# Low parts of tiles 10 to 15 by GpSimd inside block 0, their high parts one iteration sooner

## The diff under test

GpSimd, which had only the norm's scalars, a few constants and the issues of transfers, subtracts for tiles 10 to 15, one tile for each instruction, behind its issues of block 2's adjacency loads, which stay behind block 0's gate adds as before. VectorE keeps pairs 2, 3 and 4 of `h_lo`. ScalarE makes the high parts of the pairs 5, 6 and 7 in iterations 1, 2 and 3 where it made them in 2, 3 and 4.

```diff
-    DVE_LO = [2, 3, 4, 5, 6, 7]
+    DVE_LO = [2, 3, 4]
+    POOL_LO = [10, 11, 12, 13, 14, 15]
...
-    H_LO_AT = {1: 3, 2: 4, 4: 5, 5: 6, 6: 7}
-    H_HI_AT = {0: 4, 2: 5, 3: 6, 4: 7}
+    H_LO_AT = {1: 3, 2: 4}
+    H_HI_AT = {0: 4, 1: 5, 2: 6, 3: 7}
...
             if t in PE_LO:
                 eng.wait_ge(h_lo_by_act, PE_LO.index(t) + 1)
+            elif t in POOL_LO:
+                eng.wait_ge(h_lo_by_pool, POOL_LO.index(t) + 1)
             else:
                 eng.wait_ge(h_lo_by_dve, DVE_LO.index(t // 2) + 1)
...
+            def low_part_of_h(t):
+                pool.wait_ge(h_hi_ready, H_HI_ORDER.index(t // 2) + 1)
+                nc.gpsimd.tensor_tensor(h_lo[:, t, 0:H], h_full[:, t, :], h_hi[:, t, 0:H],
+                                        ALU.subtract).then_inc(h_lo_by_pool, 1)
...
             for b in range(Q):
-                if b + 1 < Q:
+                if b + 1 < Q and b != 1:
                     for g in range(G):
                         load_adj(b + 1, g)
                 for g in range(DVE_GATED[b] // GROUP, G):
                     add_gate(b, g)
+                if b == 0:
+                    for g in range(G):
+                        load_adj(2, g)
+                    for t in POOL_LO:
+                        low_part_of_h(t)
```

More of the change, by code:

```diff
@@ L168, in gnn_layer @@
         h_lo_by_dve = sem("h_lo_by_dve")
+        h_lo_by_pool = sem("h_lo_by_pool")
         h_lo_summed = sem("h_lo_summed")
```

## The computation

```python
h = jnp.maximum(_layernorm(x, axis=-1), 0.0)
s_src = jnp.einsum('bnh,h->bn', h, attn_w_src)
s_dst = jnp.einsum('bnh,h->bn', h, attn_w_dst)
scores = s_src[:, :, None] + s_dst[:, None, :] + attn_b[0]
scores = leaky_relu(scores, 0.2)
adj = adjacency_matrix.astype(float32) + eye(N)
scores = where(adj == 0, -inf, scores)
attn = softmax(scores, axis=-1)
out = x + einsum('bij,bjh->bih', attn, h)
```

## The kernel as it stood

| | before |
|---|---|
| time, median of 3 (lowest to highest) | 227.04 us (227.02 to 227.19) |
| the profiled execution's own time | 226.78 us |
| its span on the slowest core | 225.0 us (cores 222.5 to 225.0) |
| PE busy | 204.6 us (91%) |
| DVE busy | 170.2 us (76%) |
| ACT busy | 141.2 us (63%) |
| POOL busy | 34.3 us (15%) |
| mean granted TensorE clock, slowest core | 1.000 |

### Its profile

One profiled execution on the slowest core, in us unless ns is written; L12 is line 12 of the kernel. 1 busy time (PEld: TensorE's weight loads), 2 busy tenths in 40 slices (PEclk: granted clock), 3 DMA queues, 4 the chain that ended last, 5 costly groups with the idle time before them and its releaser, 6 DMA issues.

```text
span 225.0 us, 4482 instructions; the slowest of 8 cores (222.5 to 225.0 us)
## 1 busy us (share of the span) xinstructions
PE 204.6 (91%) x1717; PEld 119.4 (53%) x1717; DVE 170.2 (76%) x307; ACT 141.2 (63%) x207; POOL 34.3 (15%) x60
## 2 busy tenths in 40 slices
PE   0579977899899897999999999999999999999993
PEld 0369953354555453555555555555655555555551
DVE  0787899899999969999994589999639696552005
ACT  3397869489999948497975477799416275441000
POOL 2477500530000009000000510000006000000000
PEclk9999999999999999999999999999999999999999
DMA  5987999999940008989900297200006941000005
GB/s 124 271 325 141 165 164 161 161 194 169 149 86 4 0 3 114 164 151 174 219 26 3 36 166 173 93 3 0 0 3 93 172 138 69 3 0 3 0 0 186
DMA packets 12905, 23.09 MB, mean 103 GB/s; under 512 B 979, under 2 KB 6611, under 8 KB 12884
## 3 DMA queue, kind: packets, MB, share of 16 engines
q0 software_dynamic: 8112, 14.16, 41.0%
q1 hardware_dynamic: 4624, 8.65, 12.0%
q10 hardware_dynamic: 148, 0.01, 0.0%
HBM read 21.24 MB, written 4.19 MB: 113 GB/s over the span
## 4 chain that ended last, share of the span: by engine, by line
PE 61%; DVE 2%; ACT 2%; issue 1%; DVEq 0%
PE acc L822 18%; PE acc L823 18%; PE acc L821 18%; PE acc_rest L834 2%; PE acc_rest L838 2%; PE acc_rest L836 2%; ACT prob L428 1%; DVE h_lo L529 1%; DVEq L80 0%; PE turn_ps L792 0%; DVE score L635 0%; ACT h_hi L374 0%; DVE gated L617 0%; PE turn_ps L798 0%; DVE x_sb L665 0%
## 5 line engine op out<-in xcount | busy, mean ns | idle before, releaser
L821 PE MATMUL acc<-h_hi,prob_hi 128*128 128x460 f16 x256 | 91.3, 357 | 0.9 <-DVE prob_lo L642 0.9
L823 PE MATMUL acc<-h_hi,prob_lo 128*128 128x460 f16 x256 | 91.4, 357 | 0.0
L822 PE MATMUL acc<-h_lo,prob_hi 128*128 128x460 f16 x256 | 91.4, 357 | 0.0
L428 ACT ACTIVATE prob<-score,dots 128x512 f32<-128x512 f32 x64 | 43.2, 713 | 20.3 <-DVE score L635 20.3
L649 DVE SCALAR_TENSOR_TENSOR prob_lo<-prob,prob_hi 128x1024 f16<-128x1024 f32 x30 | 36.6, 1220 | 11.5 <-ACT prob_hi L443 11.5
L443 ACT ACTIVATE prob_hi<-prob 128x1024 f16<-128x1024 f32 x30 | 31.7, 1057 | 16.8 <-PE acc L823 14.7
L823 PEld LDWEIGHTS acc<-h_hi,prob_lo 128*128 128x128 f16 x256 | 24.8, 97 | 25.0
L821 PEld LDWEIGHTS acc<-h_hi,prob_hi 128*128 128x128 f16 x256 | 24.7, 97 | 20.0 <-DVE prob_lo L642 1.4
L822 PEld LDWEIGHTS acc<-h_lo,prob_hi 128*128 128x128 f16 x256 | 24.8, 97 | 18.6
L316 POOL DMA_DIRECT2D mask<-gate_row x11 | 14.4, 1797 | 128.2 <-ACT gate_row L417 128.2
L635 DVE SCALAR_TENSOR_TENSOR score<-s_row,d_steep,mask 128x512 f32<-128x512 f32 x44 | 31.0, 746 | 0.0
(11 more groups left out here) (72 smaller groups left out, 196.3 us busy)
## 6 DMA issues: line engine op xcount, KB each, us to landing
mask<-in_adj POOLq DMA_DIRECT2D x16, 512.0 KB, 15.7
mask<-gate_row POOLq DMA_DIRECT2D x11, 512.0 KB, 8.4
x_sb<-in_x SPq DMA_DIRECT2D x8, 512.0 KB, 10.3
out<-x_sb SPq DMA_DIRECT2D x16, 256.0 KB, 3.0
w_src_b<-in_w_src SPq DMA_DIRECT2D x1, 256.0 KB, 10.7
score<-in_w_dst ACTq DMA_DIRECT2D x1, 2.0 KB
score<-in_b ACTq DMA_DIRECT2D x1, 0.0 KB
w_sb<-in_w ACTq DMA_DIRECT2D x1, 4.0 KB, 6.9
```

The lines of the kernel that those rows point to most:

```text
L428: nc.scalar.activation(prob[:, q % 2, half, :], score[:, q % 2, half, :], ACT.Exp, bias=dots[:, j, 0:1]).then_inc(prob_ready, 1)
L821: nc.tensor.matmul(out_main, p_hi, hi[:, 0:MAIN], start=start, stop=False)
L822: nc.tensor.matmul(out_main, p_hi, lo[:, 0:MAIN], start=False, stop=False)
L823: last = nc.tensor.matmul(out_main, p_lo, hi[:, 0:MAIN], start=False, stop=stop)
```

## Timing with the edit

Run time went up by 0.87%.

The changed kernel takes 229.16 us (median of 4, 228.57 to 229.87) where the kernel before takes 227.12 us (median of 4, 227.02 to 227.50): ratio 1.0087, 95% interval 1.0063 to 1.0110. It is slower by about 2.0 us (by the interval 1.4 to 2.5 us). The profiled execution took 229.66 us, its slowest core (core 0) spans 227.9 us.

A forecast was written before the change was run, and what follows sets the result against it. TensorE was taken as the bound from unit 0 on; removing its 1.59 us wait, with nothing won at `s_row`, gave 227.04 - 1.6 = 225.4 us. Predicted: 225.5 us, range 224.5 to 227.4; faster 0.68, same 0.15, slower 0.17.

The forecast's parts named there:

- the sum: Whole kernel: 227.04 us less 1.6 us for TensorE's earlier start of block 1 gives 225.4 us.
- What bounds the kernel: TensorE from unit 0 on, idle in 70 to 136 us for only 0.42, 0.48 and 1.59 us.
- The size of the relief: At the start of block 1, TensorE about 1.6 us sooner, at some 90.8 us, and the gain should hold.
- the long wait: TensorE's 1.59 us idle ahead of unit 14, for pair 7's subtraction on VectorE; claimed to go.
- the 0.42 us wait: TensorE's shorter idle ended by a low part of h; claimed to go, but won nothing because of `s_row`.
- the wait for the row `s_row`: TensorE's wait for ScalarE at the turn of block 1's maximum, claimed to grow from 0.48 to about 0.9 us.
- GpSimd was taken as free: GpSimd idle in 65 to 75 us; 2 to 3 us per tile still finishes tiles 14 and 15 before 85.7 us.
- the strongest way to the other side: GpSimd and VectorE slow each other streaming tiles: VectorE loses 7 us, wins 3.66, about 228.5 us; slower given 0.17.
- The rival: The same slowing of VectorE by GpSimd's tile operations, time about 228.5 us; chance of slower 0.17.
- The earlier high parts: ScalarE's exponentials of iterations 1 to 3 pushed back about 1 us; VectorE waits a little for opened masks, paid from savings.

## Review

### Why the prediction was wrong

The forecast was 225.5 us (224.5 to 227.4), faster; the kernel took 229.16 us against 227.12 us, a ratio of 1.0087 (1.0063 to 1.0110). In short: GpSimd's subtractions were given no cost to VectorE in the sum, and they cost it 4.92 us.

**The main cause.** Each of the six 128x512 subtractions on GpSimd holds up one VectorE instruction by 0.50 to 0.96 us, 4.92 us in all, while VectorE is spared three subtractions of 1.22 us, 3.66 us. With these six left out of the changed kernel it took 225.07 us; with a memset of the same tiles in their place 225.16 us; with the six added to a kernel in which VectorE is spared nothing it took 232.34 us, 4.5 us more than the same kernel without them. What in the subtraction does it is less sure. The Trainium skill, in SBUF — State Buffer, "Who interferes with whom", says that a VectorE instruction with two inputs in SBUF contends with a GpSimd instruction that reads SBUF, and not with one that only writes it. The memset, which reads nothing and lengthened no VectorE instruction, agrees; but it is also shorter, 0.5 us against 1.5 us, and a longer one was not tried.

**What bounds the kernel: right.** In the kernel before, TensorE stood idle in 70 to 136 us for 0.42, 0.48 and 1.59 us only, and what ended 2.01 us of this was a low part of h (`h_lo`) from VectorE. In the changed kernel both of those waits are gone.

**The size of the relief: near, by a somewhat other path.** The prediction put it at 1.6 us at the start of block 1: the long wait goes, and what is won by the end of the 0.42 us wait is lost again to ScalarE, as the wait for the row `s_row` grows from 0.48 to about 0.9 us. Without the subtractions TensorE began block 1 2.00 us sooner than before, and the kernel took 225.07 us where the sum gave 225.4 us. Both waits for `h_lo` went, as said, and the gain held to the end; but the wait for `s_row` grew only to 0.54 us, and instead 0.34 us of waiting for VectorE's `s_lo` came ahead of unit 9.

**The step that failed: GpSimd was taken as free.** The prediction reasoned that GpSimd "does nothing in 65 to 75 us", so that even 2 to 3 us for a tile would be in time, and its sum, 227.04 - 1.6 us, has no term for what GpSimd's work does to VectorE. GpSimd's work was in time: no unit waited for a low part from GpSimd, whose last began at 74.0 us, while unit 14 started at 90.1 us. But the time that counted was VectorE's, which was busy 4.63 us of 65 to 70 us and 4.93 us of 70 to 75 us, and VectorE lost 4.92 us. The prediction named this as the strongest way to the other side: six operations of 1.5 us hold VectorE for 7 us, 3.66 us are won, and the time is 228.5 us. The mechanism was the right one, and subtractions in a row did follow each other in 1.5 us, but VectorE lost 4.92 us and not 7. That 228.5 us lies near the measured 229.16 us is luck: 227.04 + 7 - 3.66 is 230.4 us, and nothing was said on where the rest would go. The rival was given a chance of 0.17 though no row of the kernel before has a tile operation on GpSimd that could have spoken against it.

**When, not only how much.** VectorE loses 4.92 us and is spared 3.66 us, but the two sums do not meet at one place. All six delays come ahead of `s_lo`, the small tile that TensorE needs before unit 9, while the first of the three spared subtractions stood behind the `prob_lo` of unit 8. So TensorE waited 3.08 us for that `prob_lo`, then for `s_lo`, and was 4.89 us late at unit 9, practically the whole 4.92 us. From there it waited for nobody up to block 1 and so won back 3.2 us (the three waits in the kernel before, 2.49 us of idle time together, lay in this stretch; what the other 0.7 us was is not shown). More there was not to win, as TensorE no longer waited. It stayed 1.68 us behind to the end. On two of the eight cores the low granted clock (1.2 GHz) that set in with this idle time lasted about 7 us, and they lost 1.2 us more.

**The earlier high parts: the sign right, the weight missed.** They were said to cost VectorE "a little" wait for opened masks, paid from its savings. The wait was there, 0.53 us, but ahead of any saving; alone the earlier high parts started block 1 0.56 us late (227.81 us against 227.31 us, ratio 1.0020, 0.9994 to 1.0045). What the prediction did not see is that they also bring four subtractions, instead of two, ahead of unit 8, and all six, instead of four, ahead of unit 9. With the high parts back in their old iterations and all else as in the change, VectorE still lost 5.1 us, but only 3.28 us of it ahead of unit 9, which started 3.25 us late; the 3.2 us won back behind it cancelled this, and the kernel took 227.19 us against 227.07 us (ratio 1.0006, 0.9990 to 1.0022): neither gain nor loss. So with early high parts the contention costs 4.1 us (229.16 - 225.07; by the start of block 1 in the traces 3.68 us), and with the contention the early high parts cost 2.0 us (229.16 - 227.19; by the traces 1.65 us); the two act together, and a kernel with neither was not tried. For this last run 227.6 to 229.2 us had been expected, which was too high: it counted the two late delays, 1.79 us, which cost TensorE nothing.

### What to carry to other kernels

An idle GpSimd is not a place to put VectorE's work when VectorE is busy all the time: in this kernel six two-input tile operations of 128x512 cost VectorE 0.8 us each (4.92 / 6), against 0.6 us that each took off it (3.66 / 6). Weigh such a move by the time that the busy engine loses, and place it by when: a delay that comes ahead of the work that was spared is paid in full before anything is earned (4.89 of 4.92 us here), and what can be earned behind it is bounded by what waiting costs the bottleneck engine there (3.2 us here). To tell the two halves of such a move apart, leave the moved work out once, and add it once where nothing is spared.

### What the runs showed of the hardware

- A memset of 128x512 f16 on GpSimd takes 0.5 us and lengthens nothing on VectorE; a subtraction of 128x512 (f32 and f16 in, f16 out) takes 1.08 to 1.68 us everywhere but for the first of a run in two of the kernels, told below, and lengthens one VectorE instruction: by 0.8 to 1.0 us those with two tiles as inputs (`score`, `prob_lo`, search, dot), and also `s_steep` and `s_hi`, TENSOR_SCALAR instructions over four columns, which went from 0.23 and 0.22 us to 0.80 and 1.14 us.
- The subtraction's own time seems to hold some waiting too. The shortest, 1.08 us, began together with `s_hi`, which alone takes 0.22 us and took 1.14 us there: a delay of 0.92 us, nearly the subtraction's whole length. Most of those of 1.53 to 1.60 us alternate one for one with VectorE instructions of 0.7 us and more. That each side waits for the other's instruction fits these numbers, but no run takes it apart.
- VectorE does not always lose. The changed kernel's first subtraction took 4.87 us (61.22 to 66.09 us), while VectorE ran `prob_lo`, `h_lo`, a mask and a search at their normal 1.22, 1.22, 0.69 and 0.69 us; only the next search was lengthened. The added subtractions behaved the same (4.84 us). In the kernel with the high parts in their old place the first subtraction took 1.41 us and was not passed over. Why the first is passed over there and the later ones alternate with VectorE's instructions stays open.
- An idle time of 3.08 us on TensorE went with a granted clock of 0.50 for about 3.4 us on five cores, about 6.8 us on two and not at all on one, in one and the same execution; with the 1.41 us and 1.49 us idle of the kernel with the high parts in their old place all eight cores kept 1.00 through that stretch.
